# Fixed pad rows, a shorter head and loads in pieces in an attention and mixture-of-experts kernel

**Profile.** One profiled execution on the slowest core, in us unless ns is written; L12 is line 12 of the kernel. 1 busy time (PEld: TensorE's weight loads), 2 busy tenths in 40 slices (PEclk: granted clock), 3 DMA queues, 4 the chain that ended last, 5 costly groups with the idle time before them and its releaser, 6 DMA issues.

```text
span 690.8 us, 12072 instructions
## 1 busy us (share of the span) xinstructions
PE 475.6 (69%) x2465; PEld 257.0 (37%) x2466; DVE 564.1 (82%) x1498; ACT 551.9 (80%) x2346; POOL 470.6 (68%) x673
## 2 busy tenths in 40 slices
PE   3343776778788777887887778878865207989880
PEld 1111333333333333333333333333322206878780
DVE  3867799999999999999999999999987433767671
ACT  0088799999999999999999999999998005757660
POOL 4334467878877777788777777887756512777774
PEclk9998566555555555555555555555555557999996
DMA  4395563444434444444344444444440176666640
GB/s 80 102 280 181 192 184 116 131 139 126 130 115 125 121 121 134 135 122 131 112 124 121 122 134 134 119 135 112 125 140 23 41 188 202 185 200 194 196 147 6
DMA packets 67161, 93.64 MB, mean 136 GB/s; under 512 B 12551, under 2 KB 51373, under 8 KB 66841
## 3 DMA queue, kind: packets, MB, share of 16 engines
q1 hardware_dynamic: 57680, 67.25, 35.5%
q0 software_dynamic: 7840, 24.77, 10.0%
q10 hardware_dynamic: 1576, 0.95, 0.7%
HBM read 60.49 MB, written 33.28 MB: 136 GB/s over the span
## 4 chain that ended last, share of the span: by engine, by line
DVE 37%; ACT 15%; issue 13%; PE 12%; DMA 7%; SPq 4%; POOL 3%; DVEq 1%; POOLq 0%; ACTq 0%
DVE neg_max L949 20%; ACT scores L622 14%; PE side_a L745 4%; DVE bn L889 3%; PE scores L857 3%; DMA out_dram<-out_room,x_s 2%; DMA x_s<-table 2%; DVE xhat L928 2%; SPq L394 2%; PE scores L728 2%; PE scores L866 2%; DVE h_t L935 2%; DVE rows L977 1%; DMA parts_dram<-parts 1%; ACT att_t L630 1%
## 5 line engine op out<-in xcount | busy, mean ns | idle before, releaser
L622 ACT ACTIVATE scores<-scores,neg_max 128x256 f32<-128x256 f32 x1024 | 469.6, 540 | 42.9 <-DVE neg_max L949 42.8
L949 DVE TENSOR_REDUCE neg_max<-scores 128x4 f32<-128x1024 f32 x256 | 308.0, 1214 | 10.2 <-PE scores L728 8.2
L622 ACT ACTIVATION_READ_ACCUMULATOR scores<-scores,neg_max 128x1 f32 x1024 | 302.3, 300 | 0.0
L728 PE MATMUL scores<-k_stack,q_stack 64*128 64x256 bf16 x1024 | 152.8, 399 | 42.0 <-ACT scores L622 27.0
L599 POOL DMA_INDIRECT out_dram<-out_room,x_s x77 | 78.1, 1015 | 49.1 <-DVE out_room L1259 30.8
L540 POOL DMA_INDIRECT table<-rows,place_i x64 | 65.0, 1015 | 36.4 <-POOL rows L534 26.6
L728 PEld LDWEIGHTS scores<-k_stack,q_stack 64*128 64x128 bf16 x1024 | 34.4, 107 | 136.1 <-issue 78.6
L712 PE MATMUL side_b<-h_t,w_qk_s 128*128 128x256 f32 x64 | 38.3, 701 | 45.8 <-DVE next_row L1022 41.3
L679 ACT ACTIVATE hid<-scores,w_e 128x128 f32<-128x128 f32 x154 | 48.4, 365 | 19.5 <-PE scores L857 18.5
L1246 DVE TENSOR_TENSOR y_biased_s<-scores,b_s 128x128 f32<-128x128 f32 x77 | 22.4, 291 | 41.1 <-PE scores L866 37.4
L857 PE MATMUL scores<-x_t,w_e 128*128 128x128 f32 x308 | 51.6, 293 | 2.0 <-ACT x_t L672 1.7
(11 more groups left out here) (139 smaller groups left out, 903.6 us busy)
## 6 DMA issues: line engine op xcount, KB each, us to landing
x_s<-table SPq DMA_DIRECT2D x77, 192.5 KB, 3.5
parts_dram<-parts SPq DMA_DIRECT2D x32, 384.0 KB, 2.7
q_stack<-parts_dram SPq DMA_DIRECT2D x192, 64.0 KB, 2.7
k_stack<-parts_dram SPq DMA_DIRECT2D x186, 64.0 KB, 2.4
mod_b<-mod_rows SPq DMA_DIRECT2D x32, 320.0 KB, 3.7
x_s<-in_x_dram POOLq DMA_DIRECT2D x1, 3072.0 KB, 19.7
table<-pad_tile SPq DMA_DIRECT2D x14, 192.5 KB, 6.2
w1x_s<-in_w1x_dram POOLq DMA_DIRECT2D x1, 1806.0 KB, 9.3
```

Source lines behind the costliest of these rows:

```text
L622: last = act.activation(buf[:, k * L:k * L + L], buf[:, k * L:k * L + L], ACT.Exp, bias=neg_max[:, p, n:n + 1], accum_out=exp_sum[:, p, n: ...
L728: last = pe.matmul(scores[:, c, at:at + L], q_stack[p][r, g + j, t * P:t * P + P], k_stack[p][r, g + j, :], start=True, stop=True)
L949: dve.tensor_reduce(to, scores[:, (PAIRS * b.n + i) % RING, :].rearrange("p (e j m) -> p e j m", e=2, j=2), AX_X, ALU.max, negate=True).th ...
```

**Timings so far.**

- median of 3 runs: 693.72 us (692.56 to 695.99)
- the profiled execution: 692.63 us, span 690.8 us
- busy: PE / DVE / ACT / POOL: 69% / 82% / 80% / 68%
- `parts_dram<-parts` on SyncE: 32 stores of 384 KB, 2.7 us from issue to landing
- `x_s<-in_x_dram` on GpSimd: 1 load of 3072 KB, 19.7 us from issue to landing
- `w1x_s<-in_w1x_dram` on GpSimd: 1 load of 1806 KB, 9.3 us
- `table<-pad_tile` on SyncE: 14 stores of 192.5 KB, 6.2 us

**Task.**

```python
def attn(x, w_in, b_in, w_out, b_out):        # x: (32, 256, 128), 16 heads of 8
    x_proj = (x @ w_in.T + b_in).reshape(b, l, 16, -1)
    q, k, v = split(x_proj, 3, axis=-1)
    att = softmax(einsum('blhd,bmhd->blmh', q, k) * scale, axis=2)
    opt = einsum('blmh,blhd->blhd', att, v).reshape(b, l, d)
    return opt @ w_out.T + b_out

def ffn(h, router_w, w1, b1, w2, b2):         # 14 experts, 128 -> 256 -> 128, top 1
    logits = x @ router_w
    assignments = argmax(logits); weights = softmax(logits)[assignments]
    hid = gelu(x @ w1[e] + b1[e]); out = hid @ w2[e] + b2[e]    # e: the token's expert
    return out * weights

mod = (silu(c) @ wmod).reshape(32, 6, 1, 128)
sa, ca, ga, sb, cb, gb = mod                  # ga, gb: magnitude at least 0.25, sign kept
x = x + ga * attn(layernorm(x) * (1 + ca) + sa)
x = x + gb * ffn(layernorm(x) * (1 + cb) + sb)
```

**Modification.** The pads lie in the first 128 rows of each expert's room and are written in iterations 0 to 2; the tokens begin behind them (`next_row` starts 128 higher), and an expert's tiles are counted back from its last row. The loads of x from batch 8 on go out as 12 pieces of two batches, and the expert weights as 21 pieces, all on SyncE's queue ahead of the iteration's other work. The bias of queries and keys is permuted by a matmul and no longer by a trip through DRAM. VectorE normalises batch 0; ScalarE takes part in its split; its queries and keys are stored apart. The split of batch 1 goes from VectorE to GpSimd. `wmod` is loaded in two parts. The drain is reordered, VectorE makes the last `h2` itself (`own_h2`), a Gelu is run ahead on ScalarE, and the map takes fewer steps, some done in iteration 3.

```diff
-X_CHUNKS = [(0, 1), (1, 2), (2, 4), (4, 8), (8, B)]
+X_LATE = 12
+X_CHUNKS = [(0, 1), (1, 2), (2, 4), (4, 8)] + [(8 + 2 * n, 10 + 2 * n) for n in range(X_LATE)]
+PADS_AT = {0: range(0, 5), 1: range(5, 10), 2: range(10, E + 1)}
@@ sync
-            store_parts(Batch(0))
+            sp.wait_ge(first_q_ready, 1)
+            sp.dma_start(parts_dram[0, 0].rearrange("s r t -> r s t"), parts[:, 0, 0]).then_inc(parts_stored, 16)
...
+            def load_late(b):
+                if b.n < X_LATE:
+                    load_x(len(X_CHUNKS) - X_LATE + b.n)
+                k, kind = divmod(b.n - X_LATE, 2)
+                if 0 <= k < E // 2:
+                    e = slice(2 * k, 2 * k + 2)
+                    if kind == 0:
+                        sp.dma_start(w1x_s[:, e, :], w1x[:, e, :]).then_inc(w_moe_loaded, 16)
+                        sp.dma_start(b2_s[:, e, :], b2[:, 2 * k * D:(2 * k + 2) * D].broadcast_to([P, 2 * D])).then_inc(w_moe_loaded, 16)
+                    else:
+                        sp.dma_start(w2_s[:, e, :, :], w2[:, e, :, :]).then_inc(w_moe_loaded, 16)
+            def pad_front(b):
+                for e in PADS_AT.get(b.n, ()):
+                    sp.dma_start(table[ROOM * e:ROOM * e + P, :], pad_tile[:, :]).then_inc(pad_stored, 16)
             def iteration(b):
+                load_late(b)
...
                     load_stacks_by(sp, b.slot(2), (0, 1))
+                pad_front(b)
...
-            sp.wait_ge(ends_ready, 1)
-            sp.wait_ge(pad_stored, 16)
-            ends = load_many(sp, end_row, 0, E, 0, E * ROOM)
-            for e in range(E):
-                sp.dma_start(table[ds(ends[e], P), :], pad_tile[:, :]).then_inc(tails_padded, 16)
+            sp.wait_ge(map_ready, 1)
             for r in range(3):
                 sp.wait_ge(scattered[r], 16 * LT * len(range(r, B, 3)))
-            sp.wait_ge(tails_padded, 16 * E)
-            sp.wait_ge(map_ready, 1)
@@ gpsimd
-            for n in range(3):
-                root(n + 1)
-                normalise_x(Batch(n))
+            root(1)
+            root(2)
+            normalise_x(Batch(1))
+            root(3)
+            normalise_x(Batch(2))
+            split_by(pool, steps, Batch(1))
...
-                if b.n == 0:
-                    t = slice(LT * X_CHUNKS[4][0], LT * X_CHUNKS[4][1])
-                    pool.dma_start(x_s[:, t, :], x_tiles[:, t, :]).then_inc(x_loaded[4], 16)
-                if b.n == 1:
-                    pool.dma_start(w1x_s[:, :, :], w1x).then_inc(w_moe_loaded, 16)
-                if b.n == 2:
-                    pool.dma_start(w2_s[:, :, :, :], w2).then_inc(w_moe_loaded, 16)
-                if b.n == 3:
-                    pool.dma_start(b2_s[:, :, :], b2.broadcast_to([P, E * D])).then_inc(w_moe_loaded, 16)
...
             def drain():
                 last = Batch(B - 1)
+                root(B + 4)
+                modulate2(last.ago(1))
                 attention_rows(last)
                 gate(last)
                 add_bias(last)
-                root(B + 4)
                 scatter(last.ago(2))
-                modulate2(last.ago(1))
                 root(B + 5)
-                modulate2(last)
@@ scalar
-            for e in range(2):
-                act.dma_start(b_qk_dram.rearrange("(e d g) s -> e d g s", e=2, d=DH)[e],
-                              b_qk.rearrange("(e g d) s -> e d g s", e=2, g=HALF)[e]).then_inc(b_qk_turned, 16)
...
+                act.activation(gelu_first[:, :], exp_l[:, 0, 0:2], ACT.Gelu)
@@ tensor, drain
                 rank(last.ago(2))
+                turn_h2(last.ago(1))
                 turn_att(last)
+                route(last.ago(1))
                 project_v(last)
-                turn_h2(last.ago(1))
                 project_out(last)
-                route(last.ago(1))
@@ vector
+            def own_h2(b, count):
+                dve.wait_ge(h2_ready, b.n)
+                for t in range(LT):
+                    step["scaled"] = steps.did(dve.scalar_tensor_tensor(
+                        out=h_scaled[:, t, :], in0=x2_row(b, t), scalar=mv[:, 1, t, 0:1], in1=mod_b[b.slot(RING_MOD)][:, MOD_SCALE, :],
+                        op0=ALU.subtract, op1=ALU.mult))
+                dve.wait_ge(rstd_ready, count)
+                steps.after(step["scaled"])
+                for t in range(LT):
+                    last = dve.scalar_tensor_tensor(
+                        out=rows[b.slot(3)][:, t, H2:H2 + D], in0=h_scaled[:, t, :], scalar=rstd[:, 1, LT + t:LT + t + 1],
+                        in1=mod_b[b.slot(RING_MOD)][:, MOD_SHIFT, :], op0=ALU.mult, op1=ALU.add)
+                last.then_inc(h2_ready, 1)
```

More of the change, by code:

```diff
@@ L176, in build_adaln_attention_moe @@
         w_qk_s = sb("w_qk_s", [P, 2, D])
-        b_qk_s = sb("b_qk_s", [P, 2])
+        b_qk_s = sb("b_qk_s", [P, 2, 2])
+        ident_qk = sb("ident_qk", [P, P])
         b_v_s = sb("b_v_s", [P, 1])
@@ L196, in build_adaln_attention_moe @@
         eps_s = sb("eps_s", [P, 2 * LT])
-        zero_s = sb("zero_s", [P, 2])
+        gelu_first = sb("gelu_first", [P, 2])
         batch_s = sb("batch_s", [P, LT], I32)
@@ L246, in build_adaln_attention_moe @@
         in_expert = sb("in_expert", [NT, 3, E])
+        below_it = sb("below_it", [NT, E, E])
+        tiles_below = sb("tiles_below", [NT, E, E])
         sums_of = sb("sums_of", [NT, 3, E])
@@ L274, in build_adaln_attention_moe @@
         total_p = side_b[:, L + 32 + LT * E:L + 32 + (LT + 1) * E]
+        first_qk = [scores[:, 2, 512:512 + L], scores[:, 1, 0:L]]
         hidden = [scores[:, 0, m * 512:m * 512 + F] for m in range(2)]
@@ L286, in build_adaln_attention_moe @@
         stacks_set = sem("stacks_set")
+        wmod_late_loaded = sem("wmod_late_loaded")
+        b_qk_loaded = sem("b_qk_loaded")
+        first_q_done = sem("first_q_done")
+        first_high = sem("first_high")
+        first_rest = sem("first_rest")
+        first_middle = sem("first_middle")
+        first_q_ready = sem("first_q_ready")
+        first_k_stored = sem("first_k_stored")
         b_qk_turned = sem("b_qk_turned")
+        b_taken = sem("b_taken")
         w_moe_loaded = sem("w_moe_loaded")
@@ L360, in build_adaln_attention_moe @@
         out_stored = [sem(f"out_stored{s}") for s in range(SLOTS)]
-        LOADS_IN = 8
+        LOADS_IN = 9
         SETS = 5
         LOADS_STACK = 2 * COMBOS
-        LOADS_QK = 4
+        LOADS_QK = 2
+        LOADS_MOE = 3 * E // 2
         block = ctx.enter_context(nc.Block())
@@ L379, in split_by @@
             need(eng, parts_stored, 16 * b.n - 16)
+            if b.n == 2:
+                eng.wait_ge(first_k_stored, 16)
             p = b.slot(2)
@@ L421, in store_parts @@
                 steps.plain()
+            sp.wait_ge(pad_set, 2)
             sp.wait_ge(stacks_set, 4)
-            store_parts(Batch(0))
+            sp.wait_ge(first_q_ready, 1)
+            sp.dma_start(parts_dram[0, 0].rearrange("s r t -> r s t"), parts[:, 0, 0]).then_inc(parts_stored, 16)
+            sp.wait_ge(parts_stored, 16)
+            steps.plain()
             load_stacks_by(sp, 0, (0,))
             store_parts(Batch(1))
-            load_stacks_by(sp, 1, (0, 1))
             sp.wait_ge(mod_ready, 1)
             sp.dma_start(mod_rows, rows_out[:, :, :].rearrange("b r d -> b (r d)")).then_inc(mod_stored, 16)
+            load_stacks_by(sp, 1, (0, 1))
             load_x(3)
             sp.wait_ge(mod_stored, 16)
+            def load_late(b):
[12 more added lines that the diff above has]
+                    sp.dma_start(table[ROOM * e:ROOM * e + P, :], pad_tile[:, :]).then_inc(pad_stored, 16)
             def iteration(b):
+                load_late(b)
                 r = b.slot(RING_MOD)
@@ L477, in _ @@
             for stack in (q_stack[1], k_stack[1]):
-                pool.memset(stack[:, :, :], 0.0).then_inc(stacks_set, 1)
+                pool.memset(stack[:, :, :].bitcast(F32), 0.0).then_inc(stacks_set, 1)
             pool.wait_ge(consts_set, SETS)
@@ L536, in scatter @@
                                    ALU.mult).then_inc(weighted, 1)
+                if b.n == 0:
+                    pool.wait_ge(pad_stored, 16 * (E + 1))
+                pool.wait_ge(placed, b.done())
                 pool.wait_ge(weighted, b.done())
@@ L613, in _ @@
             act.activation(silu_s[:, 0, :], c_s[:, :], ACT.Exp, scale=-1.0).then_inc(exp_c, 1)
+            act.dma_start(b_qk_s[:, 0, :], b_qk).then_inc(b_qk_loaded, 16)
+            act.dma_start(wmod_s[:, 2 * D:6 * D], wmod[:, 2 * D:6 * D]).then_inc(wmod_late_loaded, 16)
             def exp_pair(b, i):
@@ L650, in drain @@
                 router_exp(last)
-            act.wait_ge(b_qk_turned, 32)
-            act.dma_start(b_qk_s[:, :], b_qk_dram).then_inc(w_qk_loaded, 16)
-            act.dma_start(b_v_s[:, :], b_v.rearrange("o d -> d o")).then_inc(w_qk_loaded, 16)
+                act.wait_ge(expl_ready, B)
+                act.activation(gelu_first[:, :], exp_l[:, 0, 0:2], ACT.Gelu)
```

(127 more changed lines are left out.)

23 lines of the change are left out of this document (1 added, 22 removed).

**Estimate beforehand.** The prediction took ScalarE's exponentials and VectorE's maxima to pace the attention loop, with removable time in three stretches: 9 + 6 + 14.5 = 29.5 us off 693.7 gives 664.2. It predicted 664 us, between 656 and 674.

**Effect.** New time over old: 0.9611, so faster.

The changed kernel took 666.57 us, median of 10 runs (664.27 to 668.41), against 693.18 us (691.6 to 696.2) for the kernel before: ratio 0.9611, 95% interval 0.9592 to 0.9629, 26.6 us less. The forecast was 664 us.

What follows compares the result with a forecast made beforehand.

Steps and rivals of the forecast that it cites:

- The passage to the experts: Last scatter to first tile load: 9.5 us from early pads and 4 us from the reordered drain.
- The forecast's largest term: Ahead of the first tile load: with pads laid early it goes out near 560.5 us, not 569.98; 9.5 us less.
- the drain: After the loop: last projection no longer held behind the batch before, VectorE makes the last h2; 4 us less.
- loading the Gelu table early: Ahead of the first Gelu: the table load of 1.28 us moves earlier; 1 us less.
- The start: Kernel start to first row maximum: 26 us instead of 34.9, 9 us less.
- The loads in pieces: First batches: 256 KB pieces recover 6 of 7.5 us of ScalarE waits, with five pad stores a batch sharing SyncE's queue.
- The expert stage: After the passage to the experts: the stage stays as it was, apart from the Gelu table.

**Why the prediction was right.**

The main cause of the 26.6 us is that the two ends of the attention loop became shorter. In the profiled executions 11.3 us went ahead of the first row maximum (34.9 to 23.6 us) and 14.0 us between the last exponential and the first tile load (39.3 to 25.3 us). The loop itself took 495.8 us before and 496.5 after, and 491.3 in a second profile of the changed kernel. At the start, the bias's trip through DRAM is the one part with a run of its own (about 4 us); in the passage it is the fourteen pad stores (10.0 us) and the drain's order (3.9 us).

- **The passage to the experts, forecast 13.5 us less, and 1 us more in the expert stage: right, at 14.0 us for the passage, but for the 1 us.** The forecast's largest term said that fourteen pad stores between the last scatter and the first tile load would go, 9.5 us; that interval, from the scatter's end, fell from 13.3 to 3.3 us, 10.0 less, where the forecast had left 3.8. In the kernel before, the last pad store landed 12 us after the map from tiles to experts was ready, so the pads had set it. It said 4 us for the drain: with the old order of the drain put back, the passage took 29.2 us and not 25.3, so 3.9. It said 1 us for loading the Gelu table early: from the first tile load to the first Gelu it took 5.8 us and not 7.2, but the whole expert stage 120.5 and not 120.8, and 120.0 to 121.4 in the other kernels with the early table, so nothing of it can be told from the spread.
- **The start, forecast 9 us less: right in direction, 2.3 us too small.** The prediction saw the bias's trip through DRAM as a wait of 3.45 us for small loads late in the head. It acted earlier, on the loads of x. With its two stores put back alone, the first x loads took 5.9 us to land and not 3.0, and the first maximum came at 28.2 us and not at 23.6 or 24.3: about 4 us. The prediction also laid the late first maximum to VectorE's work behind the first scores; but 10.0 of the 11.3 us went ahead of the first scores, and 1.3 between them and the maximum. Of the rest, the pieces alone took 3.4 us off the head in the kernel before, 1.6 of them chance between two executions. What is left, some 3 us, falls to VectorE's normalising, the split on GpSimd and the separate stores, which no run parts.
- **The loads in pieces, forecast 6 us less after the pads: the step that was mis-sized.** The pieces do what was said and more: alone, in the kernel before, they took the kernel to 681.47 us beside 689.53 before, and the stretch from the first row maximum to the seventh batch's reciprocal from 119.9 to 112.8 us, 7.1 less. But the prediction counted 6 of 7.5 us, which left 1.5 for five pad stores a batch on SyncE's queue. They cost 7.2 us in the first profiled execution and 3.4 to 4.2 in three others, against the kernel with one pad an iteration and GpSimd's wait for the pads moved (113.3 us in that stretch). Each store of the parts behind five pads held SyncE for 5.3 to 7.8 us, and for 2.8 to 4.2 without them; the stacks came late, and TensorE and VectorE waited for them. In the kernel before, two such stores beside the big loads had held it for 9.6 and 9.2 us: the pads replaced one delay by another.
- **Where in the pads the cost lies.** It is their place in the queue, not GpSimd's wait for them. Moving that wait off GpSimd left the ratio to the kernel before at 0.9613 against 0.9611, since the late stacks then held up the next batch (18.4 us); spreading the pads as well gave 0.955. Of this last gain, 4.4 us lie in the stretch above (117.7 to 113.3 us) and 3.1 in later batches, where the granted clock was higher.
- **The expert stage was forecast unchanged, and was.** TensorE's granted clock rose to full speed in time for it, although the pause ahead of it became 14 us shorter: 1.00 from 560 to 580 us, against 1.00 from 580 to 600 us before.

That the forecast of 664 us missed by only 2.6 us is partly luck, since its errors offset one another: between the two profiled executions, the start gave 2.3 us more than forecast, the loop 6.8 less (0.8 lost where 6 were to be gained; the second profile gained 4.5), and the passage with the expert stage 0.2 less.

**What to carry to other kernels.**

Work that must be done at some time isn't free because it moved off the last stretch: look at which queue it enters, and at which transfer on the chain stands behind it. Smaller loads alone had gained 7.1 us in the first seven batches; five stores of 192.5 KB in one gap, in three batches, took back all of that in one execution and 3.4 to 4.2 us in three others. With the same stores one a batch those batches took 113.3 us, against 112.8 with smaller loads and no early pads at all. Where two waits overlap, taking one away may show only the other.

**What the runs showed of the hardware.**

- **Two DMAs of 0.5 KB in small pieces delayed the larger loads beside them.** The bias was written to DRAM two floats at a time. With that, loads of 64 to 256 KB issued in the first 5 us, on both SyncE's and ScalarE's queue, took 5.6 to 6.8 us to land (5.9 to 7.9 in two kernels with the old head), without it 2.1 to 5.4 (five profiles). A load of 16 KB, issued in the same microsecond as the two stores, landed after 1.7 us and was not delayed. The Trainium skill, in "DMA: Bandwidth & Descriptors", Specifications, says that transfers under 512 B fall short of the line rate because the engine reads, modifies and writes. The trace shows more than the small transfers' own rate, the delay of the loads beside them; that it comes of this reading and writing no run here shows.
- **Some small VectorE operations end only when the GpSimd operation beside them does.** In the head of the changed kernel a `tensor_scalar` on 32x128 that takes 0.21 us elsewhere takes 1.20, twice (at 18.06 and 20.15 us), each time beside a GpSimd operation of 1.15:

```profile
18.03 1.15 POOL L397 TENSOR_TENSOR rest<-qk,parts 128x512 f32<-128x512 f32 x1
18.06 1.20 DVE L1157 TENSOR_SCALAR mod_tmp<-mod_tmp 32x128 f32<-32x128 f32 x1
```

  In the kernel before, the same kind of operation took 2.03 us beside GpSimd's issue of the 3 MB load (2.50 us), and 0.22 us with the loads in pieces alone: 1.8 of the 3.4 us that the pieces took off the head. The Trainium skill, in "SBUF — State Buffer", "SBUF: two separate sides", calls the port pair that the two engines share an exclusive lock, held for the whole instruction, and the 1.20 beside 1.15 us agrees.
- **A higher granted clock goes with a shorter loop, by some 3 us.** With the pads spread, the clock was 0.61 from 120 to 200 us and 0.60 from 200 to 280, where the changed kernel had 0.50, that is, stretches at the upper level of 2.4 GHz among those at 1.2. Many batches took 14.9 to 15.0 us and not 15.4, and the 24 batches from the seventh reciprocal on took 364.0 us against 367.3. Over all eight profiles the order is the same. With a mean clock of 0.56 from 145 to 510 us these batches took 364.0 us, with 0.53 (two profiles) 365.6, and with 0.50 or 0.51 (five) 367.0 to 367.4. ScalarE is the busiest engine there (79 of 80 us), not TensorE. No run set the clock by itself, so this is a relation and not a tested cause; what raised the clock is open.
